# Softmax maxima added to the transposed scores by a product, in a two-layer attention kernel

**Trace summary.** The page is one execution under the profiler, slowest core; times in us unless marked ns, Lnnn a source line. Parts: engine busy times, 40 slices in busy tenths (PEclk is TensorE's granted clock), DMA queues, the critical chain, the costliest instruction groups (busy, mean ns, idle before and its releaser), DMA issues.

```text
span 130.9 us, 2395 instructions; the slowest of 8 cores (127.5 to 130.9 us)
## 1 busy us (share of the span) xinstructions
PE 111.8 (85%) x915; PEld 85.9 (66%) x920; DVE 78.0 (60%) x192; ACT 57.3 (44%) x97; POOL 36.0 (27%) x38
## 2 busy tenths in 40 slices
PE   6998999908889998964959999999986789999961
PEld 2563569906667777734547979897775567788740
DVE  5956237507465995445963176799366786982261
ACT  0609484510458786610113051565212778755620
POOL 8970098000000921116930000500006410221110
PEclk9995899997579999999599999999999999999998
DMA  3891015666694000000000000036665400000011
GB/s 87 128 274 46 0 51 164 182 188 199 169 224 83 5 0 5 3 0 0 0 0 0 5 0 0 0 57 183 179 194 167 123 0 8 0 5 0 0 45 47
DMA packets 7022, 9.22 MB, mean 70 GB/s; under 512 B 903, under 2 KB 6265, under 8 KB 7012
## 3 DMA queue, kind: packets, MB, share of 16 engines
q1 hardware_dynamic: 7012, 9.08, 26.3%
HBM read 2.98 MB, written 0.30 MB: 25 GB/s over the span
## 4 chain that ended last, share of the span: by engine, by line
PE 48%; DVE 15%; SPq 11%; issue 11%; ACT 6%; DMA 4%; POOL 2%; DVEq 0%
SPq L377 10%; PE bank_b L457 6%; PE bank_a L502 5%; PE bank_a L561 4%; PE bank_b L535 4%; PE bank_b L686 4%; PE bank_a L665 4%; PE bank_c L553 4%; PE bank_b L526 4%; ACT probs L1079 3%; PE bank_a L457 3%; PE bank_b L490 3%; PE bank_a L584 3%; ACT q_aug L1057 3%; DMA q_aug<-rel 2%
## 5 line engine op out<-in xcount | busy, mean ns | idle before, releaser
L842 DVE TENSOR_REDUCE neg_max<-bank_a 98x2 f32<-98x392 f32 x40 | 21.0, 559 | 7.5 <-PE bank_a L502 7.2
L1079 ACT ACTIVATE probs<-bank_b 98x784 f32<-98x784 f32 x24 | 19.1, 823 | 10.9 <-PE bank_b L535 10.8
L535 PE MATMUL bank_b<-q_aug,k_aug 128*98 128x196 f32 x96 | 14.1, 273 | 1.8 <-ACT q_aug L1057 1.8
L502 PE MATMUL bank_a<-k_aug,q_aug 128*98 128x196 f32 x80 | 14.8, 286 | 0.3
L1219 POOL COPY conv_w<-conv_rows 126x1568 f32<-126x1568 f32 x3 | 9.2, 3123 | 19.8 <-DMA conv_rows<-in_conv_block 19.8
L1215 POOL TENSOR_TENSOR attn<-attn,sums 128x196 f32<-128x196 f32 x11 | 6.7, 605 | 28.9 <-DVE sums L867 28.9
L1057 ACT ACTIVATE q_aug<-bank_b 4x784 fp32r<-4x784 f32 x12 | 9.7, 808 | 10.8 <-PE bank_b L526 10.8
L457 PE MATMUL bank_b<-idle 128*128 128x512 bf16 (+1 forms) x43 | 12.5, 423 | 2.0 <-DVE idle L967 1.2
L502 PEld LDWEIGHTS bank_a<-k_aug,q_aug 128*98 128x98 f32 x80 | 10.4, 176 | 4.3 <-DVE neg_max L842 2.6
L535 PEld LDWEIGHTS bank_b<-q_aug,k_aug 128*98 128x98 f32 x96 | 11.4, 173 | 2.4 <-ACT q_aug L1057 2.4
L553 PE MATMUL bank_c<-probs,v_aug 128*32 128x196 f32 x192 | 11.3, 334 | 0.0
(11 more groups left out here) (116 smaller groups left out, 194.4 us busy)
## 6 DMA issues: line engine op xcount, KB each, us to landing
q_aug<-rel SPq DMA_DIRECT2D x16, 128.6 KB
q_aug<-high SPq DMA_DIRECT2D x8, 147.0 KB
k_aug<-high SPq DMA_DIRECT2D x8, 147.0 KB
conv_rows<-in_conv_block SPq DMA_DIRECT2D x7, 110.2 KB
q_aug<-low SPq DMA_DIRECT2D x4, 147.0 KB
k_aug<-low SPq DMA_DIRECT2D x4, 147.0 KB
w_o<-in_w_o SPq DMA_DIRECT2D x2, 288.0 KB
w_qkv<-in_w_qkv SPq DMA_DIRECT2D x1, 432.0 KB
```

The costliest lines, as they stand in the source:

```text
L502: ins = mm(tile_a(use)[0:HALF, z * T:(z + 1) * T], q_aug[:, n // 2, i, n % 2, z * HALF:(z + 1) * HALF], k_aug[:, n // 2, i, n % 2, :], sta ...
L535: ins = mm(tile_b(use)[0:HALF, m, z * T:(z + 1) * T], k_aug[:, p, i, m, z * HALF:(z + 1) * HALF], q_aug[:, p, i, m, :], start=True, stop=True)
L842: v.tensor_reduce(neg_max[:, i, n // 4, :, n % 4], tile_a(use)[0:HALF, 0:2 * T].rearrange("p (z t) -> p z t", z=2), AX_X, ALU.max, negate= ...
L1079: s.activation(probs[0:HALF, pair % PROBS].rearrange("p m z t -> p m (z t)"), tile_b(use)[0:HALF, :, 0:2 * T], ACT.Exp).then_inc(b_done_of ...
```

**Timings so far.**

- time, median of 2 runs: 132.79 us (132.72 to 132.86)
- time of the profiled execution: 132.82 us
- its span on the slowest core (core 6): 130.9 us
- spans of the 8 cores: 127.5 to 130.9 us
- TensorE busy (matmuls): 111.8 us, 85% of the span
- TensorE weight loads: 85.9 us, 66%
- VectorE busy: 78.0 us, 60%
- ScalarE busy: 57.3 us, 44%
- GpSimd busy: 36.0 us, 27%
- mean granted TensorE clock, core 6: 0.944

**Task.**

```python
# layer 0, per image and head
attn = jnp.einsum('bqd,bkd->bqk', q * scale, k)
attn = (attn.reshape(b * nh, h, w, h, w) + rel_h[:, :, :, :, None] + rel_w[:, :, :, None, :]).reshape(b * nh, h * w, h * w)
attn = jax.nn.softmax(attn, axis=-1)
out = jnp.einsum('bqk,bkd->bqd', attn, v)
out = out.reshape(b, nh, h, w, hd).transpose(0, 2, 3, 1, 4).reshape(b, h, w, c)
return out @ proj_w.T + proj_b
```

**Modification.** The unit rows, the turned maxima and their write into `q_aug` go. The transposed scores of a pair are left open for accumulation, and for each head two products are added to them: the weights are the head's column of negated maxima, broadcast over 98 columns, and what moves is the identity of 98, twice (once for each half of the keys). Each adds the maxima of half the queries to both halves of the keys. The order of the steps is one pair at a time, all scores are taken through bank_a, and the transfer that resets the maxima's rows between the layers is left out.

```diff
-    parts = G * PARTS
-    steps = [("first", 0, 0), ("first", 0, 1), ("scores", 0, 4), ("scores", 0, 5), ("max", 0, 0), ("scores", 0, 6),
-             ("scoresT", 0, 0), ("scores", 0, 7), ("scoresT", 0, 1), ("scores", 0, 8), ("scores", 0, 9)]
-    for part in range(parts - 1):
-        fill = [("scores", i, n) for i, n in later_heads(part)]
-        fill += [None] * (2 * FP - len(fill))
-        if part == parts - 3 and layer:
-            fill[2:4] = [("residual", 0, 0), ("residual", 0, 1)]
-        if part == parts - 2:
-            fill[0:3] = [("project", 0, q) for q in range(QUADS)]
-        steps += [("max", *divmod(part + 1, PARTS)), ("values", *divmod(part - 1, QUADS)) if part else None,
-                  fill[0], fill[1], ("scoresT", *divmod(2 * part + 2, PAIRS)),
-                  fill[2], ("scoresT", *divmod(2 * part + 3, PAIRS)), fill[3]]
-    steps += [("values", 1, 1), ("project", 1, 0), ("values", 1, 2), ("project", 1, 1)]
+    steps = [("scores", 0, 0), ("scores", 0, 1), ("scoresT", 0, 0)]
+    for n in range(G * PAIRS):
+        i, p = divmod(n, PAIRS)
+        for m in range(2):
+            if n < G * PAIRS - 1:
+                steps += [("scores", *divmod(2 * n + 2 + m, NH))]
+            steps += [("bias", i, 2 * p + m)]
+        if n < G * PAIRS - 1:
+            steps += [("scoresT", *divmod(n + 1, PAIRS))]
+        else:
+            if layer:
+                steps += [("residual", 0, 0), ("residual", 0, 1)]
+            steps += [("project", 0, q) for q in range(QUADS)]
+        if n >= 2 and n % 2 == 0:
+            steps += [("values", *divmod(n // 2 - 1, QUADS))]
+    steps += [("values", 1, 2), ("project", 1, 0), ("project", 1, 1)]
     steps += [("mean", 0, 0), ("project", 1, 2), ("var", 0, 0)] if layer == 0 else [("project", 1, 2)]
-    return [step for step in steps if step]
-def later_heads(part):
-    start = 2 * FP * (part + 2) + FP
-    return [divmod(n, NH) for n in range(start, min(start + 2 * FP, G * NH))]
+    return steps
...
-        neg_max = sb("neg_max", [HALF, G, PARTS, 2, 2 * FP])
+        neg_max = sb("neg_max", [HALF, G, NH, 2], F32R)
+        ident_r = sb("ident_r", [HALF, HALF], F32R)
...
-            sp.dma_start(q_aug[0:2 * FP].bitcast(F32).rearrange("r l i c t -> r (l i c) t"),
-                         key_rows[0:2 * FP, 0:T].unsqueeze(1).to_broadcast([2 * FP, HC * IC, T])).then_inc(max_cleared, 16)
...
-            def scores_first(layer, i, p):
-                use = ("first", layer, i, p)
+            def scores_t(layer, i, p):
+                use = ("scoresT", layer, i, p)
                 b_wait_free(pe, use)
                 for m in range(2):
                     for z in range(2):
-                        ins = mm(tile_b(use)[0:HALF, m, z * T:(z + 1) * T], q_aug[:, p, i, m, z * HALF:(z + 1) * HALF],
-                                 k_aug[:, p, i, m, :], start=True, stop=True)
-                ins.then_inc(b_full_of(use), 1)
-            def transpose_max(layer, i, f):
-                use = ("max", layer, i, f)
-                b_wait_free(pe, use)
-                if (i, f) == (0, 0):
-                    keep_warm(tile_b(use)[:, 0, 0:T], WARM["max", layer])
-                    for p in range(FP):
-                        b_wait_done(pe, ("first", layer, i, p))
-                else:
-                    for n in (4 * f + 2, 4 * f + 3):
-                        a_wait_done(pe, ("scores", layer, i, n))
+                        mm(tile_b(use)[0:HALF, m, z * T:(z + 1) * T], k_aug[:, p, i, m, z * HALF:(z + 1) * HALF],
+                           q_aug[:, p, i, m, :], start=(z == 0), stop=False, skip_group_check=True)
+            def add_max(layer, i, n):
+                p, m = divmod(n, 2)
+                use = ("scoresT", layer, i, p)
+                a_wait_done(pe, ("scores", layer, i, n))
                 for z in range(2):
-                    ins = mm(tile_b(use)[0:2 * FP, 0, z * HALF:(z + 1) * HALF], neg_max[:, i, f, z], ident[0:HALF, 0:HALF], start=True, stop=True)
-                ins.then_inc(b_full_of(use), 1)
-            def scores_t(layer, i, p):
-                use = ("scoresT", layer, i, p)
-                b_wait_done(pe, ("max", layer, i, p // FP))
-                b_wait_free(pe, use)
-                for m in range(2):
-                    for z in range(2):
-                        ins = mm(tile_b(use)[0:HALF, m, z * T:(z + 1) * T],
-                                 k_aug[:, p, i, m, z * HALF:(z + 1) * HALF], q_aug[:, p, i, m, :], start=True, stop=True)
-                ins.then_inc(b_full_of(use), 1)
+                    dst = tile_b(use)[0:HALF, m, 0:2 * T].rearrange("p (k t) -> p k t", k=2)
+                    ins = mm(dst[:, :, z * HALF:(z + 1) * HALF],
+                             neg_max[:, i, n, z:z + 1].to_broadcast([HALF, HALF]),
+                             ident_r[:].unsqueeze(1).to_broadcast([HALF, 2, HALF]), start=False, stop=(z == 1),
+                             skip_group_check=True)
+                if m:
+                    ins.then_inc(b_full_of(use), 1)
...
-                    pe.wait_ge(max_cleared, 16)
+                pe.wait_ge(key_rows_spread, SPREADS)
+                pe.wait_ge(ident_ready, 1)
                 pe.wait_ge(aug_loaded[0], 16 * MOVES * (layer + 1))
                 for product, i, n in attention_steps(layer):
...
-            def maxima_first(layer, p):
-                use = ("first", layer, 0, p)
-                b_wait_full(dve, use)
-                v.tensor_reduce(neg_max[:, 0, p // FP, :, p % FP * 2:p % FP * 2 + 2].rearrange("p z m -> p m z"),
-                                tile_b(use)[0:HALF, :, 0:2 * T].rearrange("p m (z t) -> p m z t", z=2),
-                                AX_X, ALU.max, negate=True).then_inc(b_done_of(use), 1)
...
             def attention(layer):
-                for p in range(FP):
-                    maxima_first(layer, p)
-                maxima(layer, range(2 * FP, 2 * FP + 6))
-                for part in range(G * PARTS - 1):
-                    heads = [NH * i + n for i, n in later_heads(part)]
-                    maxima(layer, heads[0:2])
-                    if layer == 0 and part == 1:
-                        dve.wait_ge(sums_padded, 1)
-                    if part:
-                        normalise(layer, *divmod(part - 1, QUADS))
-                    maxima(layer, heads[2:4])
+                if layer == 0:
+                    dve.wait_ge(sums_padded, 1)
+                for n in range(G * PAIRS):
+                    maxima(layer, *divmod(n, PAIRS))
+                    if n >= 4 and n % 2 == 0:
+                        normalise(layer, *divmod(n // 2 - 2, QUADS))
+                normalise(layer, 1, 1)
...
-            def save_max(layer, i, f):
-                use = ("max", layer, i, f)
-                b_wait_full(act, use)
-                s.activation(q_aug[0:2 * FP, f * FP:(f + 1) * FP, i],
-                             tile_b(use)[0:2 * FP, 0, 0:T].unsqueeze(1).unsqueeze(1).to_broadcast([2 * FP, FP, 2, T]),
-                             ACT.Copy).then_inc(b_done_of(use), 1)
...
-                save_max(layer, 0, 0)
                 if layer:
                     ln_rstds(2)
-                for p in range(FP):
-                    softmax(layer, 0, p)
-                for part in range(G * PARTS - 1):
-                    save_max(layer, *divmod(part + 1, PARTS))
-                    if part:
-                        take_attn(layer, *divmod(part - 1, QUADS))
-                    for p in range(FP):
-                        softmax(layer, *divmod(FP * (part + 1) + p, PAIRS))
-                for q in (QUADS - 2, QUADS - 1):
-                    take_attn(layer, G - 1, q)
+                for n in range(G * PAIRS):
+                    softmax(layer, *divmod(n, PAIRS))
+                    if n >= 2 and n % 2 == 0:
+                        take_attn(layer, *divmod(n // 2 - 1, QUADS))
+                take_attn(layer, G - 1, QUADS - 1)
...
-                k, c = divmod(n, 2)
-                s.activation(k_aug[:].rearrange("p (l k) i c t -> p k c l i t", k=FP)[:, k, c],
-                             key_rows[:, 0:T].unsqueeze(1).unsqueeze(1).to_broadcast([AUG, PARTS, G, T]),
-                             ACT.Identity, bias=key_rows[:, T + n:T + n + 1]).then_inc(key_rows_spread, 1)
+                i, c = divmod(n, 2)
+                s.activation(k_aug[:, :, i, c], key_rows[:].unsqueeze(1).to_broadcast([AUG, HC, T]), ACT.Copy
+                             ).then_inc(key_rows_spread, 1)
...
+            s.activation(ident_r[:], ident[0:HALF, 0:HALF], ACT.Copy).then_inc(ident_ready, 1)
```

More of the change, by code:

```diff
@@ L57 @@
 MOVES = 10
+SPREADS = 4
 QUADS = NH // 4
@@ L62 @@
 BLOCKS = -(-T // BLK)
-PARTS = 3
-FP = PAIRS // PARTS
 IC = G * 2
@@ L130, in attention_uses_b @@
 def attention_uses_b(layer):
-    return [(product, layer, i, n) for product, i, n in attention_steps(layer) if product in ("first", "max", "scoresT")
```

(51 more changed lines are left out.)

**Forecast.** The prediction took VectorE and TensorE as nearly tied in the attention loops. It summed 2 x 2.5 - 2 x 1.5 - 1.1 = +0.9 us, giving 133.7 us, range 131.0 to 136.6 us.

**Effect.** New time over old: 0.966, so faster.

The kernel with the change takes 128.39 us (median of 11 runs; before: 132.91 us, 10 runs on the same chips). The ratio is 0.966, 95% interval 0.961 to 0.971: faster by 3.4%.

The account below looks back on a forecast made before the run.

Parts of the forecast that it names:

- 2.5 us more of TensorE in each layer: Attention loops: 48 added products at 0.11 us (5.3 us), less 1.6 us of maxima loads and 1.16 us of idle products.
- nearly a tie: Attention loop of layer 0: VectorE takes four maxima in 2.14 us and goes straight on with sums; TensorE is close behind.
- 1.16 us of idle products: Ahead of the first turn of the maxima: six idle products removed, taking 1.16 us off TensorE in each layer.
- The room on TensorE: Attention stretches of both layers: TensorE busy 22.26 of 24.30 and 21.15 of 23.30 us, so 2.0 to 2.15 us idle each.
- Recovered wait of 1.5 us in each layer: Layer starts and waits for the row: without ScalarE's writes of maxima, TensorE loses about 1.5 us of idle time per layer.
- the looser end of each layer: End of each layer's attention: expected to pull the time down, but entered as nothing.
- The reset transfer: Start of layer 1: dropping the transfer that resets the maxima's rows also removes the 1.12 us wait before the first product.
- The clock: Layer 0's stretch: mean granted clock 0.86, so added products would pay for that too; pulls time up, entered as nothing.
- The other side: Both layers: VectorE limits, added products fill TensorE gaps, each keeps 2 us of earlier start; 128.5 us; faster by over 2%: 0.15.

**Why the prediction was wrong.**

- **The main cause.** It is the way from a layer's first scores to its first exponential, above all in layer 0. Before the change it led over two pairs of scores, idle products, the turn of the maxima and a write on ScalarE, 5.5 us in layer 0; now it takes 3.0 us, and layer 0 as a whole takes 29.4 us instead of 31.7. In layer 1, at full clock, the way is 4.3 instead of 4.7 us and the layer 29.0 instead of 29.2 us. That a layer moves one for one with that way was shown where the clock is steady: with v in layer 1 scaled by the inverse roots of k, which are ready long before its own, the first exponential came 0.97 us earlier, and layer 1 was 0.94 us shorter. With 2.3 us of copies put on ScalarE ahead of layer 0's first exponential, it came 1.8 us later, and the kernel was back at the time of before (ratio 1.003, 0.997 to 1.009); layer 0 then grew by 3.5 us, so that part of this goes with a longer time at the low clock. The transfer that resets the maxima's rows between the layers was the second part, 1.5 us.

- **The step that failed: 2.5 us more of TensorE in each layer.** The prediction took 48 added products at 0.11 us, less what is removed, as time of the layer. The products take 0.09 us each at full clock, and little of it is time of the layer: with 36 of the 48 left out, some 3.3 us of TensorE, layer 1 was only 0.4 us shorter (28.57 against 28.96 us) and four heads of the loop took 3.24 instead of 3.27 us. Layer 0 was 1.1 us shorter, half of it by an earlier first exponential. The loop goes at the pace of a cycle through both engines, in which VectorE has about 3.0 us of maxima and sums for four heads and a gap of 0.3 us. The prediction had called the two engines nearly a tie and then summed TensorE alone. It also took off 1.16 us of idle products in both layers; in layer 1, at full clock, these six took 0.68 us. The Trainium skill ("TensorE: Matmul & The Clock Gate", section on LDWEIGHTS) puts a weight load at its columns over 1.2 in ns; for 98 columns that is an estimate of 82 ns. The trace, 0.09 us per product where they follow each other, lies close to it.

- **The room on TensorE was read from the wrong column.** It took 2.0 to 2.15 us a layer as all that TensorE had idle, from its matmul busy time (21.15 of 23.30 us in layer 1). The weight loads were busy 17.17 us of the same 23.30, which leaves 6.1 us. The Trainium skill ("Perfetto Trace Analysis", section Identifying the Most-Contended Engine) says that the busy share of matmuls is no good measure of how close TensorE is to its limit, because pipelined instructions look smaller in a trace, and names the busy share of the weight loads, beside the share of peak arithmetic, in its place. This case agrees that the weight loads show the room better: 3.3 us of products found place in layer 1 at a cost of 0.4 us.

- **Recovered wait of 1.5 us in each layer, wrong in kind.** The gain was entered as idle time of TensorE that would be filled, with the same cap in both layers. It is latency ahead of the loop, and much of it counts as busy (scores, idle products, turn). Layer 0 gained 2.3 us and layer 1 only 0.2. In layer 1 the first exponential stood behind another wait that the turn of the maxima had hidden: the inverse root of v's norm on ScalarE, fed by GpSimd's sums. With v scaled by the roots of k in the kernel before, nothing changes there (29.21 against 29.20 us); in the kernel after it frees 0.94 us. The rest of layer 1 came out even: 2.1 us less between its first and last exponential, 2.3 us more behind the last one, where the residual and the projections of image 0 now hold up the last values. The prediction gave the looser end of each layer nothing, without a number.

- **The reset transfer: right in sign, too small.** Said 1.1 us, from TensorE's wait ahead of layer 1's first product; measured 1.5 us with that transfer alone removed from the kernel before. The row that was read names a transfer of k as what ended that wait. The reset acts further ahead, by holding up the issues behind it on SyncE: the second of them took 3.06 us in the chain of waits, 0.6 us is the usual. The Trainium skill ("DMA: Bandwidth & Descriptors", section Why a DMA increments its semaphore by 16 and not by 1) says that a transfer runs on the largest number of engines, up to 16, that divides the slowest dimension of its source and of its destination. This one writes four rows, so an estimate by that rule is 4 of 16 engines, a share of 0.25. The trace agrees roughly: in the kernel before, the DMA engines of core 6 were busy at a share of 0.20 to 0.21 from 87.0 to 88.5 us, behind the reset's issue at 83.98 us.

- **The clock.** The prediction expected added products to pay for layer 0's low clock. Four windows over the whole of layer 0, the first two from cores 4 and 6 of the kernel before, show how much of the gain is the clock:

```profile
27.42:58.19 30.77, 25.99 (x252) 20.16 (x253) 20.12 (x57) 15.43 (x24) 7.59 (x8) 0.94 0.27 66
29.73:61.44 31.71, 26.75 (x251) 20.75 (x253) 20.08 (x57) 15.55 (x24) 7.59 (x8) 0.89 0.28 69
```

  and from cores 0 and 4 of the kernel after:

```profile
27.64:56.64 29.00, 26.49 (x269) 22.51 (x271) 20.34 (x59) 11.91 (x18) 7.74 (x8) 0.93 0.30 77
27.64:57.20 29.56, 27.30 (x270) 23.56 (x271) 20.21 (x59) 11.92 (x18) 7.62 (x8) 0.90 0.29 75
```

  The third number from the end of a row is the granted clock. At nearly the same clock (0.94 and 0.93) layer 0 takes 30.77 and 29.00 us, so 1.8 of the 2.3 us do not come from the clock. On these two cores the first exponential comes 5.29 and 2.73 us after the first product, so 2.6 us of earlier start gave 1.8 us. The rest of the 2.3 us goes with less time at 1.2 GHz: of the first 24 us, 6.7 us on six of the eight cores before, 3.4 to 6.2 us after. What brought the clock back sooner stays open. The number of products is not it: with 36 of the 48 added ones left out TensorE was at 1.2 GHz for 3.4 us on five cores and 5.3 to 6.2 us on the others, no longer than with all of them.

- **The other side.** The sentence on how the kernel could be faster, at 128.5 us, named what happened in layer 0: the added products fill gaps in TensorE's time, and about 2 us of earlier start are kept. Its part on layer 1 did not hold. That 128.5 us lies so near the measured 128.39 us is luck: it left out the reset transfer, which gave 1.5 us, and counted 2 us in layer 1, which gave 0.2 us.

**What to carry to other kernels.**

When a loop is paced by a cycle of waits between engines, cost a change in two separate sums: work in the loop counts only as far as it lengthens the cycle of waits that paces it, while latency ahead of the loop counts nearly in full, whichever engine has it. Read TensorE's room from its weight loads, not from matmul busy time. And before taking the same gain for each layer, look in each for what stands next in line at the place that the change frees, and for what a new order of steps puts ahead of the last ones: here one layer gained 2.3 us and the other 0.2.

**What the runs showed of the hardware that was not expected.**

- After its wait for transfers, TensorE ran at 1.2 GHz for several microseconds of layer 0 on every core. With copies put ahead of layer 0's first exponential, behind which TensorE stood idle once more for 1.11 us on core 6, it was at that clock for 10.1 us on four cores (6.7 to 12.5 us on the others) instead of 3.4 to 6.2 us, and layer 0 grew by 3.5 us for 2.3 us of copies.
- Two issues of transfers that take 1.2 us in a row took 3.7 us right behind a transfer of 73.5 KB onto four rows. Without that transfer they took 1.2 us, and the next such pair 2.5 us.
- Products of 98 columns of weights and 196 moving columns in fp32r, with broadcast weights or a broadcast moving operand, follow each other at 0.09 us at full clock, as those without a broadcast do.
